# A graph kernel: GpSimd waits, at each group of 4 gathers, for TensorE's sums of the tiles 24 back

## What was changed

GpSimd waits at the head of each group of 4 tiles until TensorE has summed the group six groups earlier (`BEHIND = 6`, so 24 tiles back), in the first convolution and in the layers. The older waits stay.

```diff
+BEHIND = 6
...
-            def gather_sources(table, phase, par, twice, group_free, rest=STEP, picked_in=()):
+            def gather_sources(table, phase, par, twice, group_free, rest=STEP, picked_in=(), summed_up=None):
...
                     for r in range(QUART):
                         s = QUART * q + r
+                        if summed_up and r % 4 == 0 and summed_up(s // 4):
+                            pool.wait_ge(*summed_up(s // 4))
+                            pool.sem_inc(gathers_go, 1)
...
-                gather_sources(a["x"], 0, par, twice, free, padded if last else STEP)
+
+                def pairs_summed(four):
+
+                    earlier = four < BEHIND
+                    if earlier and not due(i):
+                        return None
+                    return pair_done[(four - BEHIND) % 8], i if earlier else i + 1
+
+                gather_sources(a["x"], 0, par, twice, free, padded if last else STEP, (), pairs_summed)
...
-                    gather_sources(x_rows, l + 1, par, twice, free, padded if last else STEP, path.picks)
+                    def chunks_summed(four):
+
+                        earlier = four < BEHIND
+                        if earlier and not due(l * STEPS + i):
+                            return None
+                        ch = (four - BEHIND) % 8
+                        return s_done[ch % 4], 2 * (l * STEPS + i - earlier) + ch // 4 + 1
+
+                    gather_sources(x_rows, l + 1, par, twice, free, padded if last else STEP, path.picks, chunks_summed)
```

## The computation

```python
# first convolution: weights per edge from a small network on 8 radial numbers
x = silu(edge_radial @ W1 + b1); x = silu(x @ W2 + b2); tpw = x @ W3 + b3
...
hs_e, hv_e = hs[src], hv[src]                      # gather
m0, m1 = products of hs_e, hv_e, edge_sh and tpw
agg = segment_sum(messages, dst) / sqrt(16)
# second convolution: three spline layers on the result
z = einsum('nc,kco->nko', x, W)
for s in range(8): msg = msg + basis[:, s, None] * z[src, wi[:, s]]   # gather
agg = segment_sum(msg, dst) / clip(cnt, 1)
x = bn(leaky(agg + x @ R + b) + x)
```

## The kernel as it stood

| what | us |
|---|---|
| median of 3 runs (15017.25 to 15025.63) | 15019.8 |
| the profiled execution's own time | 15017.37 |
| its span in the profile | 15015.6 |
| PE busy (96%) | 14448.4 |
| DVE busy (81%) | 12142.2 |
| POOL busy (74%) | 11116.0 |
| ACT busy (22%) | 3304.5 |

### Its profile

One profiled execution on the slowest core, in us unless ns is written; L12 is line 12 of the kernel. 1 busy time (PEld: TensorE's weight loads), 2 busy tenths in 40 slices (PEclk: granted clock), 3 DMA queues, 4 the chain that ended last, 5 costly groups with the idle time before them and its releaser, 6 DMA issues.

```text
span 15015.6 us, 190917 instructions
## 1 busy us (share of the span) xinstructions
PE 14448.4 (96%) x59227; PEld 7992.0 (53%) x59227; DVE 12142.2 (81%) x20033; ACT 3304.5 (22%) x4009; POOL 11116.0 (74%) x11712
## 2 busy tenths in 40 slices
PE   7999999999899999999989999999998999999997
PEld 3444444444455555555545555555555555555554
DVE  7999888888887877777777777777777777777777
ACT  1222222222222222222212222222221222222222
POOL 7777777777677777777767777777776777777775
PEclk9889888888899999999999999999998999999999
DMA  2111111111111111111111111111111111111111
GB/s 47 21 22 22 21 21 22 21 21 21 33 23 24 24 23 24 23 23 24 23 33 23 24 23 24 24 23 24 23 24 32 24 23 23 24 23 23 24 23 30
DMA packets 877312, 367.81 MB, mean 24 GB/s; under 512 B 599967, under 2 KB 868800, under 8 KB 876992
## 3 DMA queue, kind: packets, MB, share of 16 engines
q0 software_dynamic: 376896, 205.99, 9.4%
q1 hardware_dynamic: 329708, 131.81, 3.6%
q10 hardware_dynamic: 170644, 29.29, 1.1%
HBM read 329.58 MB, written 36.61 MB: 24 GB/s over the span
## 4 chain that ended last, share of the span: by engine, by line
POOL 66%; issue 23%; PE 5%; DVE 4%; DMA 1%; POOLq 0%; SPq 0%; ACT 0%; DVEq 0%; ACTq 0%
POOL xg L582 66%; PE ps L1483 2%; DVE big L1067 1%; PE ps L1499 1%; PE ps L1472 1%; PE ps L1585 0%; DVE big L1064 0%; PE ps L1466 0%; DVE big L1007 0%; PE ps L1571 0%; DVE R L978 0%; DVE big L1001 0%; POOL big L582 0%; PE ps L1597 0%; DMA meta_items<-big 0%
## 5 line engine op out<-in xcount | busy, mean ns | idle before, releaser
L582 POOL DMA_INDIRECT xg<-x_rows,idx x8499 | 8021.0, 944 | 2665.9 <-issue 2643.0
L1585 PE MATMUL ps<-xw,big 128*128 128x512 f32 x10584 | 4772.1, 600 | 102.2 <-DVE big L1270 95.8
L1571 PE MATMUL ps<-big 128*128 128x256 f32 x18816 | 4489.5, 387 | 3.3 <-DVE big L1278 3.3
L803 ACT COPY big<-ps 128x1024 f32<-128x1024 f32 x2352 | 2380.7, 1012 | 8206.4 <-PE ps L1571 8206.4
L1571 PEld LDWEIGHTS ps<-big 128*128 128x128 f32 x18816 | 3436.6, 190 | 1131.6 <-issue 732.0
L582 POOL DMA_INDIRECT xg<-in_x,idx x3125 | 3005.7, 962 | 974.7 <-issue 947.5
L1585 PEld LDWEIGHTS ps<-xw,big 128*128 128x128 f32 x10584 | 1943.6, 190 | 2566.9 <-issue 2368.3
L1278 DVE TENSOR_TENSOR big<-ps,xg 128x512 f32<-128x512 f32 x2352 | 1620.1, 689 | 1697.2 <-DMA xg<-x_rows,idx 1666.9
L1261 DVE TENSOR_TENSOR big<-ps,onehot 128x1024 f32<-128x1024 f32 x2352 | 2860.5, 1216 | 0.0
L1483 PE MATMUL ps<-w,big 65*128 65x256 f32 x6272 | 1945.8, 440 | 112.1 <-DVE big L1067 111.8
L1483 PEld LDWEIGHTS ps<-w,big 65*128 65x128 f32 x6272 | 1243.8, 214 | 1429.9 <-issue 1226.3
(11 more groups left out here) (147 smaller groups left out, 6525.6 us busy)
## 6 DMA issues: line engine op xcount, KB each, us to landing
xg<-x_rows,idx POOLq DMA_INDIRECT x8499, 2.4
row_of<-pick_rows SPq DMA_DIRECT2D x294, 192.0 KB
xg<-in_x,idx POOLq DMA_INDIRECT x3125, 2.3
agg_rows<-rts ACTq DMA_DIRECT2D x294, 64.0 KB
meta<-in_coord_t SPq DMA_DIRECT2D x294, 48.0 KB
big<-in_rad SPq DMA_DIRECT2D x196, 64.0 KB
meta<-meta_items SPq DMA_DIRECT2D x392, 32.0 KB
idx<-in_src_t SPq DMA_DIRECT2D x392, 16.0 KB
```

Source lines behind the costliest of these rows:

```text
L582: return nc.gpsimd.indirect_dma_start(out=dst_tile, out_offset=None, in_=table, in_offset=bass.IndirectOffsetOnAxis(ap=index, axis=0))
L803: nc.scalar.copy(S[:, par, :, 4 * ch:4 * ch + 4, :].rearrange("p k n s -> p n k s"), ps[:, two, :].rearrange("p b (n k s) -> p (b n) k s", ...
L1571: tr = nc.tensor.matmul(ps[:, 2 * (ch % 2) + r // 2, 256 * (r % 2):256 * (r % 2) + 256], xm[:, at].rearrange("p a c -> p (a c)"), bm[:, at ...
L1585: nc.tensor.matmul(ps[:, 6, :], row_hot[:, k, b, :], xw[:, b, :], start=(b == 0), stop=False)
```

## Timing with the edit

The edit cost 9.0% of the run time.

The changed kernel takes 16,373.06 us (16,355.74 to 16,392.67) against 15,019.17 us before. The ratio is 1.0901, with a 95% interval of 1.0889 to 1.0913, so the change makes the kernel 9% slower. The profiled execution spans 16,400.0 us.

The account below looks back on a forecast made before the run. GpSimd's gathers were taken to pace the kernel; the change closes a loop of 6.0 (or 4) + 30.4 + 12.1 us, 46.5 to 48.5 per step against 40.6, times 97: 580 to 780 us, likeliest 680, 15,700 us; range 15,400 to 15,860.

Parts of the forecast that it names:

- GpSimd's pace: Whole kernel before: GpSimd's gathers pace it at 1.27 us each, about 40.6 us per 32-tile step of the first convolution.
- The layers lose nothing, at most 30 us: Layers: new waits should be open already, the needed sums being done 3 us earlier; nothing expected, at most 30 us in all.
- The circle, and the wait that closes it: First convolution: last group held for the second pair of sums starts at least 4.5 us later, delaying radials; 46.5 to 48.5 us per step.
- 12.1 us from the last group's start to the new radials: First convolution: from the start of a step's last gather group until the radials let TensorE go on, 12.1 us.
- 6.0 us (4 at the faster clock) from the radials to the fourth pair of sums: First convolution, TensorE: radials to fourth pair of sums takes 6.0 us, or an estimated 4 at the faster clock.
- Six groups of gathers in 24 x 1.27 = 30.4 us: First convolution, GpSimd: six groups of gathers must follow the fourth pair of sums, at 1.27 us per gather, 30.4 us.
- The stretch in the rows was a late one, so the radials might come in time elsewhere: First convolution: TensorE further along elsewhere, radials arrive before needed, time stays at 15,020 us; chance of within 0.2% 0.06.

Follow-up runs that it names:

- run 14: Not a label: in "in that run 14 were followed", 14 counts waits; that run is the changed kernel with 11 filling products before the radials wait, 16,319.57 us.

## Afterwards

### Why the prediction was wrong in size and right in kind

The prediction was 15,700 us, 680 us more than before; the kernel took 16,373.06 us, 1,354 more.

The main cause of the measured outcome is a circle of three waits in the first convolution that the new waits close. TensorE can't make the fourth pair of sums of a step before it has the radials of the next step. GpSimd's second group of 4 gathers of the next step waits for that pair, and the other six groups follow it in order. SyncE's queue sends for the radials after these only when the last gather has landed. Cut at the third place (the radials loaded ahead of the indices, with every new wait left in), the kernel took 15,104.61 us and not 16,373.06. Each round takes 54.1 us where a step had taken 40.2, and 98 steps make the 1,366 us that the first convolution takes longer.

*GpSimd's pace.* The prediction started from 1.27 us for each gather as the pace of the kernel. A gather is still 961 ns busy, as before, but GpSimd stopped setting the pace of the first convolution: it waited 1471.0 us there for TensorE.

*The layers lose nothing, at most 30 us.* Right. They took 20 us more, and with the new waits in the layers alone the kernel took 15,049.81 us, 1.0014 of the time before.

*The circle, and the wait that closes it.* The prediction began with the last group of a step, held back for the second pair of sums, and added up a round from the radials over the fourth pair and six groups to the next radials. That round is the one in the trace, but the wait that closes it is the second group's, for the fourth pair, 8.9 us of idle time on average. The last group itself hardly waits any more: it did in 12 of 94 steps. It would make a loss of this size alone too: with only that group waiting, the kernel took 16,340.11 us, in a round of its own through TensorE's work up to the second pair. That both rounds are about as long (54.1 and 53.3 us) was in no forecast.

*12.1 us from the last group's start to the new radials.* Right: 3373.42 to 3385.49 is 12.1 us after the change as well.

*6.0 us (4 at the faster clock) from the radials to the fourth pair of sums.* The upper value was right: 3329.64 to 3335.6. The prediction left out the 0.8 us more until the gather starts.

*Six groups of gathers in 24 x 1.27 = 30.4 us.* This is the step that failed, a term that was mis-sized. From the second group of a step to its last it was 37.0 us in one round read from the timeline (3336.42 to 3373.42) and 35.5 us on average, since the groups did not follow each other at GpSimd's own pace: behind the second, the third group waited in nearly every step and the next two in 52 of 95, for pairs of sums that came up to 7.9 us apart while TensorE ran at 1.2 GHz. The prediction took the clock into one term of the circle only, where a row showed it, and let the sums behind it come in time. It is not so after a long wait: in that round the granted clock was 0.50 for 22.4 us from the moment that the radials came. With the wait filled by products of no use (18 of them, 11.8 us a step) the clock over 1000 to 4900 us was 0.94, and the time fell by 416 us to 15,956.82; one round of that run took 46.3 us, with 30.3 us for the six groups, close to the lower sum of the prediction. On average over the steps of the changed kernel the terms were 5.9 + 0.8 + 35.5 + 12.0 = 54.3 us, where the prediction had 46.5 to 48.5. The Trainium skill, "TensorE: Matmul & The Clock Gate", Part 1, says that the array's clock stands at half unless activity releases it. The 0.50 behind the wait agrees with it; that TensorE stayed there for 22.4 us, 22.36 of them busy by the profile, does not follow from that sentence.

*The stretch in the rows was a late one, so the radials might come in time elsewhere.* This was the way to no loss. The place was not typical in one respect: before, only some 40 steps of 98 waited for radials at all. It does not help, since the new waits tie the gathers to the sums in every step: after, TensorE waited for radials 97 times.

*The rivals that the runs struck out.* That GpSimd loses its lead and can't win it back can explain 53 us at most, as the kernel with the radials loaded first and all the new waits shows (3988.3 us against 3935.0 between the first and last sums of its first convolution). That the order of the loads is worth something in itself is not so: without new waits it gave 15,034.22 us, a ratio of 1.0005. How the loss divides between the circle and the clock is known only within bounds: of the 13.9 us a step, 4.8 are the clock by the time of the kernel with the 18 products, and 7.8 by its one round of 46.3 us, an estimate.

### What to carry to other kernels

Before you tie a leading engine to a trailing one, write down everything that is released by the leader's progress, in-order DMA queues above all: a load that stands behind a wait for the leader hangs on it too, and if the trailing engine needs that load, the new wait closes a circle whose time for one round replaces the pace of the slowest engine. The lead must cover the whole way round, not only the buffer; here the kernel with the two loads reordered bore the same waits for 0.55%. And where a new wait leaves TensorE idle once in each step, price the work behind it at 1.2 GHz too (here some 10 to 25 us of it), on every term of the circle that waits for TensorE, not only on the first.

### What the runs showed of the hardware that was not expected

- A short idle time could be enough to lose the clock for long. In the changed kernel with 11 products of no use put into each such wait, after 1.7 us of waiting for a DMA, behind 7.3 us of dense products and 26 us at 1.00, the granted clock was 0.53 over the next 22 us. Of the 17 waits of 1.3 to 2.0 us in that run 14 were followed by 0.52 or 0.53 and 3 by 0.84; with 18 such products, of 37 waits of 0.8 to 1.5 us, 32 were followed by 0.84 to 1.00.
- It did not come back at once either: in the changed kernel, after a wait of 11.3 us (ended at 3329.64), TensorE was at 0.50 for 22.4 us, though matmuls followed each other with hardly a gap (22.36 us busy by the profile). After its next wait, 10.2 us long, the clock over the next 22 us was 0.77, and so it was in the kernel before after a wait of 2.7 us. What decides between the two was not tested.
- A wait and a count on GpSimd that are already satisfied are not seen between gathers: the idle time between two stayed 0.30 us, and with eight more of each in every step of the layers, all three layers together took 20 us more in 10,809.
